# Token attention with the general key's share added on VectorE, a reordered start, and another split of the expert scatters

### Which function is being tuned?

```
def tok(x, general_token, W_qkv, b_qkv, W_proj, b_proj, ln_g, ln_b):   # x: 4 x 512 x 256, 16 heads of 16
    gt = layernorm(general_token @ W_proj + b_proj, ln_g, ln_b)         # the same for all 4 batches
    kv_in = concatenate([x, gt], axis=1)                                # 513 rows
    q, k, v = split_heads(kv_in @ W_qkv + b_qkv)
    attn = softmax(einsum('bhqd,bhkd->bhqk', q, k) * hd ** -0.5)
    out = einsum('bhqk,bhkd->bhqd', attn, v)
    return merge_heads(out) @ W_proj + b_proj
h = tok(x, ...)
h = h + relative_attention(layernorm(h), ...)
z = layernorm(h)                                                         # 2052 tokens
topk_idx, topk_w = gate(z)                                               # 8 of 32 experts, weights
final = sum over the 8 of topk_w * (silu(z @ wg[e].T) * (z @ wu[e].T)) @ wd[e].T
h = h + final + shared_mlp(z)
```

### Which lines change?

In token attention the general key no longer has its scores on TensorE, and its value no longer enters the output's PSUM sum. VectorE subtracts the row maximum from the general key's score (already there for the maxima), ScalarE exponentiates 128x16 numbers, and VectorE adds share and weighted value where the output is divided by its sums. All four first projections precede the general token's steps, which are interleaved with the first row scores; projected parts have four buffers instead of two. `PLACED` goes from 11 to 8, the last chunk's rows are scattered straight from SBUF (32 transfers of 104 rows instead of 24 of 128 and 8 of 32), the shared expert's output has 5 buffers instead of 6, and one output projection of the second stage comes after the ranking of pairs.

```diff
-PLACED = 11
+PT_WHOLE = (NCH - 1) * BLKP // 128
+PLACED = 8
 # PE, key_scores and weigh_values
-                        for p in range(2):
-                            m = nc.tensor.matmul(tb[i % 3][0:4, :], kg_op[:, 2 * grp + p, :],
-                                                 q_op[b % 2][:, 2 * grp + p, :], start=p == 0, stop=p == 1)
-                        m.then_inc(t_filled, 1)
...
-                    if c == 0:
-                        nc.tensor.matmul(ps_o[:], vg_blk[:, grp].rearrange("p j x -> p (j x)"), pg[:, G % 2, :],
-                                         start=True, stop=False)
 # PE, start
+                project(0, 0)
+                project(0, 1)
+                general_projected()
+                pe.wait_ge(w_high, 2)
+                pe.wait_ge(w_low, 2)
+                project(0, 2)
+                general_mean()
+                project(0, 3)
+                general_variance()
                 for m_ in range(LEAD):
                     row_scores(m_)
+                    if m_ in (0, 1):
+                        general_part(2 * m_)
+                        general_part(2 * m_ + 1)
+                    if m_ == 2:
+                        general_value()
+                    if m_ == 3:
+                        general_rows()
+                    if m_ == 11:
+                        value_bias()
 # ACT
                 def general_exponentials(G):
-                    nc.scalar.activation(pg[:, G % 2, :], tb[i % 3][0:4, :], ACT.Exp, scale=SCALE).then_inc(t_freed, 1)
+                    act.wait_ge(less_max, G + 1)
+                    if G >= 4:
+                        act.wait_ge(ctx_ready, G - 3)
+                    nc.scalar.activation(pg[:, G % 4, :], dg[:, G % 2, :], ACT.Exp, scale=SCALE).then_inc(gen_exp, 1)
 # DVE, end of maxima
+                        V.tensor_tensor(dg[:, G % 2].rearrange("p (e l c) -> p e l c", e=2, l=2),
+                                        gk_.rearrange("p c (l e) -> p e l c", e=2),
+                                        mx1[:].rearrange("p (e l c) -> p e l c", e=2, l=2),
+                                        ALU.subtract).then_inc(less_max, 1)
 # DVE, normalise
-                    V.reciprocal(rsum[:], heads[:, :, :, HD]).then_inc(recip_done, 1)
+                    p_g = pg[:, G % 4, :].rearrange("p (e l c) -> p c l e", e=2, l=2)
+                    dve.wait_ge(gen_exp, G + 1)
+                    V.tensor_tensor(psum[:].rearrange("p c (l e) -> p c l e", e=2),
+                                    heads[:, :, :, HD].rearrange("p c (l e) -> p c l e", e=2), p_g,
+                                    ALU.add)
+                    for e in range(2):
+                        m = V.tensor_tensor(pv[:]..., p_g[:, :, :, e]..., v_of..., ALU.mult)
+                    link(m)
+                    V.reciprocal(rsum[:], psum[:])
+                    link(V.tensor_tensor(pv[:], heads[:, :, :, 0:HD], pv[:], ALU.add))
...
-                                    heads[:, :, :, 0:HD], rsum[:].unsqueeze(3).to_broadcast([128, QC, 4, HD]),
+                                    pv[:], rsum[:].unsqueeze(3).to_broadcast([128, QC, 4, HD]),
 # GpSimd
+def scatter_last(nc, pool, moe):
+    c = NCH - 1
+    pool.wait_ge(moe.slotted, c + 1)
+    pool.wait_ge(moe.weighed, c + 1)
+    for b in range(B):
+        for k in range(TOPK):
+            nc.gpsimd.indirect_dma_start(moe.rows[:], bass.IndirectOffsetOnAxis(ap=moe.slot_i[:, c % 2, b, k:k + 1], axis=0),
+                                         moe.row[:, c % ROWBUF, b, :], None).then_inc(moe.last_scattered, 16)
 # second stage, chunk
-                    if 0 < c < NCH - 1:
-                        for j in range(tiles_after(c - 2) if c > 1 else 0, tiles_after(c - 1)):
-                            scatter_rows(nc, pool, moe, j)
-                    if c == NCH - 1:
-                        for j in range(tiles_after(NCH - 3), PLACED):
+                    if c > 0:
+                        for j in range(tiles_after(c - 2) if c > 1 else 0, min(tiles_after(c - 1), PLACED)):
                             scatter_rows(nc, pool, moe, j)
 # third stage
-                for j in range(PLACED, PT):
+                for j in range(PLACED, PT_WHOLE):
                     scatter_rows(nc, pool, moe, j)
+                scatter_last(nc, pool, moe)
-        ST, SY = PT, 6
+        ST, SY = PT, 5
```

More of the change, by code:

```diff
@@ L58, in tiles_after @@
 def tiles_after(c):
[L60 removed]
+    return (c + 1) * BLKP // 128
 CAP = TP + 128
@@ L83, in split_matmul @@
     return m
-CONST_PARTS = [("hm8", 8), ("hm16", 2 * H), ("m4", 4), ("sel", 128), ("rows", 8), ("mask4", PAIRS * 4),
-               ("mask16", PAIRS * H), ("diag", C), ("one", 1)]
+CONST_PARTS = [("hm8", 8), ("hm16", 2 * H), ("m4", 4), ("sel", 128), ("rows", 8), ("mask16", PAIRS * H), ("diag", C), ("one", 1)]
 CONSTS = sum(n for _, n in CONST_PARTS)
@@ L133, in token_attention @@
         k_op = [sb(f"k_op{i}", [128, PAIRS, N], F32R) for i in range(2)]
-        full = sb("full", [128, 2, N])
+        full = sb("full", [128, 4, N])
         split = sb("split", [128, 2, 2, N], F32R)
@@ L141, in token_attention @@
         probs = sb("probs", [128, 2, 4, N])
-        pg = sb("pg", [4, 2, N])
+        dg = sb("dg", [128, 2, 2 * 2 * QC])
+        pg = sb("pg", [128, 4, 2 * 2 * QC])
+        pv = sb("pv", [128, QC, 4, HD])
+        vg = sb("vg", [128, C])
         osb = sb("osb", [128, N])
+        psum = sb("psum", [128, QC, 4])
         rsum = sb("rsum", [128, QC, 4])
@@ L253, in jobs_at @@
             return at
-        FIRST = {1: ("P", 0, 2), 3: ("P", 0, 3), 4: ("V", 0, 0), 5: ("V", 0, 1), 6: ("G", 0, 1), 9: ("X", 0, 0)}
+        FIRST = {4: ("G", 0, 0), 5: ("V", 0, 0), 6: ("V", 0, 1), 9: ("X", 0, 0), 10: ("G", 0, 1)}
         LAST = [("S", 4 * B - 1, 0), ("C", B - 1, 0), ("C", B - 1, 1)] + [("O", B - 1, i) for i in range(3)]
-        JOBS = [("P", 0, 0), ("P", 0, 1), ("G", 0, 0)] + [FIRST[m] for m in sorted(FIRST)]
+        JOBS = [("P", 0, j) for j in range(4)] + [FIRST[m] for m in sorted(FIRST)]
         for n in range(END):
@@ L355, in _ @@
                                      ones[:].unsqueeze(1).to_broadcast([2, PAIRS, N])).then_inc(ones_loaded, 16)
+                store_part(0, 0)
+                store_part(0, 1)
+                spread_half(0, 0, (0,))
                 store_part(0, 2)
@@ L388, in split_part @@
                     eng.wait_ge(part_stored[s], 16 * n)
-                engine.tensor_copy(split[:, s, 0, :], full[:, s, :]).then_inc(part_high[s], 1)
+                engine.tensor_copy(split[:, s, 0, :], full[:, j, :]).then_inc(part_high[s], 1)
                 eng.wait_ge(part_high[s], n + 1)
-                engine.tensor_tensor(split[:, s, 1, :], full[:, s, :], f32(split[:, s, 0, :]),
+                engine.tensor_tensor(split[:, s, 1, :], full[:, j, :], f32(split[:, s, 0, :]),
                                      ALU.subtract).then_inc(part_split[s], 1)
@@ L443, in general_key @@
                     for c in range(QC):
-                        m = nc.tensor.matmul(jb[:, 8 * c:8 * c + 8], full[:, 0, 128 * c:128 * c + 128], kgb[:, t, :],
+                        m = nc.tensor.matmul(jb[:, 8 * c:8 * c + 8], full[:, 2 * t, 128 * c:128 * c + 128], kgb[:, t, :],
                                              start=True, stop=True)
@@ L590, in _, with general_projected, general_mean, general_variance @@
                 pe.wait_ge(w_low, 1)
-                project(0, 0)
-                project(0, 1)
                 gp = ps_o[:]
-                pe.wait_ge(loaded, 6 * 16)
-                for j in range(KC):
-                    for k in range(KC):
[L599 to L613, removed]
+                def general_projected():
+                    pe.wait_ge(loaded, 6 * 16)
+                    for j in range(KC):
+                        for k in range(KC):
+                            m = nc.tensor.matmul(gp[:, j:j + 1], w_proj[:, k, 128 * j:128 * j + 128],
+                                                 cols[:, GT + k:GT + k + 1], start=k == 0, stop=k == KC - 1)
+                    m.then_inc(gt_pe, 1)
+                def general_mean():
+                    pe.wait_ge(gt_dve, 1)
+                    for k in range(KC):
+                        m = nc.tensor.matmul(gp[:, 2:3], mean_all[:], g[:, k:k + 1], start=k == 0, stop=k == KC - 1)
+                    m.then_inc(gt_pe, 1)
+                def general_variance():
+                    pe.wait_ge(gt_dve, 3)
+                    for k in range(KC):
+                        m = nc.tensor.matmul(gp[:, 3:4], mean_all[:], g[:, 4 + k:5 + k], start=k == 0, stop=k == KC - 1)
+                    m.then_inc(gt_pe, 1)
+                def general_part(j):
+                    if j == 0:
+                        pe.wait_ge(gt_dve, 11)
+                        for s_ in w_loaded:
+                            pe.wait_ge(s_, 16)
                     for k in range(KC):
@@ L616, in _ @@
```

(82 more changed lines are left out.)

119 lines of the change are left out of this document (44 added, 75 removed).

### What does the profiler show before the change?

The page is one execution under the profiler, slowest core; times in us unless marked ns, Lnnn a source line. Parts: engine busy times, 40 slices in busy tenths (PEclk is TensorE's granted clock), DMA queues, the critical chain, the costliest instruction groups (busy, mean ns, idle before and its releaser), DMA issues. The chain is left out here.

```text
span 1148.9 us, 14843 instructions
## 1 busy us (share of the span) xinstructions
PE 920.8 (80%) x4077; PEld 558.4 (49%) x4077; DVE 541.9 (47%) x1275; ACT 426.8 (37%) x1060; POOL 481.2 (42%) x370
## 2 busy tenths in 40 slices
PE   4899999999999858998784813429999999999960
PEld 3543344444433345555452413318777766676640
DVE  4755655645673165597496713001444444343320
ACT  2145554444554522343232111104444444444430
POOL 4220020020000042413554745640688788878882
PEclk8778898878988865886675557659999999999985
DMA  6444033023000040003233346958688888998877
GB/s 155 127 158 115 2 93 113 2 88 98 3 2 3 1 139 0 8 8 91 83 112 121 108 123 240 295 130 321 121 146 153 147 147 147 148 150 151 143 109 153
DMA packets 86201, 127.96 MB, mean 111 GB/s; under 512 B 18089, under 2 KB 69417, under 8 KB 84395
## 3 DMA queue, kind: packets, MB, share of 16 engines
q0 software_dynamic: 30496, 44.95, 21.8%
q1 hardware_dynamic: 49402, 64.43, 20.6%
q10 hardware_dynamic: 6225, 17.63, 4.7%
HBM read 70.79 MB, written 67.79 MB: 121 GB/s over the span
## 5 line engine op out<-in xcount | busy, mean ns | idle before, releaser
L873 DVE TENSOR_REDUCE a_mx<-a_mb 128x1 f32<-128x512 f32 x256 | 163.2, 685 | 123.6 <-PE a_mb L457 121.4
L1200 POOL DMA_INDIRECT moe_rows<-m_prow,m_pslot x136 | 138.7, 1020 | 123.2 <-DMA m_pslot<-moe_tok_slot 75.4
L2186 POOL DMA_INDIRECT moe_sum<-e_y,e_rows x108 | 167.6, 1552 | 37.8 <-issue 22.9
L2057 PE MATMUL e_gu<-e_w_all,e_xT 128*128 x648 | 169.9, 385 | 0.5 <-DVE e_xT L2259 0.5
L701 ACT ACTIVATE a_probs<-a_tb 128x512 f32<-128x512 f32 x256 | 135.8, 591 | 90.6 <-PE a_tb L483 89.5
L2265 DVE SCALAR_TENSOR_TENSOR e_hid<-e_gu,e_rows,e_silu 128x128 f32<-128x128 f32 x162 | 56.9, 351 | 138.4 <-ACT e_silu L2151 94.3
L2057 PEld LDWEIGHTS e_gu<-e_w_all,e_xT 128*128 128x128 f32 x648 | 110.1, 189 | 9.6 <-issue 0.7
L2186 POOL DMA_INDIRECT out<-e_y,e_rows x54 | 83.9, 1554 | 65.7 <-ACT e_y L2163 55.4
L2076 PE MATMUL e_y<-e_w_all,e_hidT 128*128 x324 | 96.8, 381 | 0.0
L2259 DVE COPY e_xT<-e_x 128x256 f32<-128x256 f32 x162 | 68.7, 425 | 43.0 <-PE e_x L2046 36.7
L457 PE MATMUL a_mb<-a_k_op,a_q_op 48*128 48x512 f32 x256 | 84.3, 533 | 4.4 <-DVE a_mx L873 3.9
(11 more groups left out here) (312 smaller groups left out, 1434.7 us busy)
## 6 DMA issues: line engine op xcount, KB each, us to landing
e_rows<-moe_rows SPq DMA_DIRECT2D x162, 146.0 KB
e_w_all<-in_w_exp ACTq DMA_DIRECT2D x8, 1536.0 KB
a_parts<-a_split SPq DMA_DIRECT2D x16, 512.0 KB, 2.8
a_q_op<-a_parts SPq DMA_DIRECT2D x96, 64.0 KB, 2.6
a_k_op<-a_parts SPq DMA_DIRECT2D x84, 64.0 KB, 2.3
moe_rows<-in_fill SPq DMA_DIRECT2D x33, 146.0 KB, 5.3
out<-moe_sum POOLq DMA_DIRECT2D x8, 520.0 KB, 9.7
moe_tok<-m_row SPq DMA_DIRECT2D x5, 468.0 KB
```

Source lines behind the costliest of these rows:

```text
L873: V.tensor_reduce(mx[:, G % 2, e, pl, c:c + 1], mb[i % 3][:], AX_X, ALU.max).then_inc(m_freed, 1)
L1200: nc.gpsimd.indirect_dma_start(moe.rows[:], bass.IndirectOffsetOnAxis(ap=moe.pslot[0:n, j % PBUF, k:k + 1], axis=0), moe.prow[0:n, j % PBU ...
L2057: m = nc.tensor.matmul(ps_gu[n % 2][:, 0:2 * INNER], xT[:, n % 3, 128 * k:128 * k + 128], w_all[:, bass.ds(e, 1), 2 * INNER * k:2 * INNER ...
L2186: nc.gpsimd.indirect_dma_start((out, acc, acc2)[n % SUMS][:], bass.IndirectOffsetOnAxis(ap=rows[:, n % XBUF, C + E:C + E + 1].bitcast(I32) ...
```

### How long did it take before?

| | |
|---|---|
| time, median of 3 runs | 1166.88 us (1161.35 to 1178.32) |
| profiled execution | 1150.76 us, span 1148.9 us |
| busy, share of the span | PE 80%, PEld 49%, DVE 47%, ACT 37%, POOL 42% |
| TensorE granted clock, mean | 0.817 |
| token attention | to about 400 us |
| second stage | to about 700 us |
| third stage | from 700 us to the end |

### Faster or slower?

Change in run time: -2.5%.

The changed kernel takes 1137.62 us, the median of 10 runs (1113.18 to 1143.55), beside 1160.39 us for 10 runs of the kernel before (1141.89 to 1178.32). The ratio is 0.975, 95% interval 0.964 to 0.987. Medians here are of all runs; ratios with an interval use only runs within 1.5% of the fastest of the same kernel, so the two can differ by a per cent. The profiled execution took 1126.87 us.

The account below looks back on a forecast made before the run. Token attention was taken to run at TensorE's pace (busy 191 of 200 us). Gains of 20 + 5 + 8 = 33 us off 1166.9 us gave 1134 us, between 1108 and 1158 us.

Parts of the forecast that it names:

- The main term: Token attention: TensorE sheds the general key's scores and the general value's product in 16 groups, a net gain of 20 us.
- the start: At the start of token attention, projections fill a wait for the general token's chain: an estimated gain of 5 us.
- the hand-over to the experts: Experts' stage: starting near 682 instead of 701 us brings the loop forward by some 8 us, not the full 19.
- the sum: Token attention: about 31 us off TensorE in 16 groups, about 10 us taken back, leaving a gain of 20 us.
- The 10 us taken back: Token attention: VectorE's four operations hold the only job bank about 1.5 us longer; TensorE wants it later in some 12 groups.
- the scatters still fit: Experts' stage: 72 scatters instead of 48, 90 us to about 772 us, end before the loop, which began at 806 us.
- The prediction's own rival: Moved scatters crowd shared-expert transfers, loop 25 us later, job bank stalls eat TensorE's gain: about 1192 us; chance of slower 0.05.

### Why was the prediction right in sum, and which of its terms were wrong?

The prediction was 1134 us; 1137.6 was measured. It took 33 us off 1166.9 us, the median of three runs; measured were 22.8 us off 1160.4, the median of ten, so 6.5 us of the closeness are a lower start. The main term was right in place and sign. Two smaller ones, the start and the hand-over to the experts, had the wrong sign.

**The main cause: token attention ends 26 us earlier, since TensorE has less to do there and is granted a higher clock.** Seven traces with the new token attention end it at 389 to 405 us (mean 395), four with the old one at 410 to 435 (mean 421), with no overlap. With the new token attention and the old later stages the kernel took 1129.9 us beside 1153.7, and 1130.4 beside 1155.5 on another chip, by the medians as much as the whole change gave. The ratios with an interval say less: 0.987 (0.980 to 0.995) for the second pair and 0.975 (0.964 to 0.987) for the whole change, which overlap, and the fastest of 15 runs of the kernel before took 1125.7 us, 1 us more than the fastest of this half. The new later stages with the old token attention took 1155.4 us beside 1155.5 (ratio 1.013, 1.000 to 1.025) and, on another chip, 1174.7 beside 1153.3: no gain there, at best none lost. So the gain arises in token attention; that all of it does is shown by the medians only.

**The size of that term: the sum was nearly right, and a higher clock came on top.** The sum took 31 us off TensorE by the busy time of the removed matrix products, and gave 10 back for VectorE's longer hold of the one side bank. From first to last exponential the stretch fell by 35 us, from 343 (334 to 354, four traces) to 308 (303 to 317, seven). The busy tables of the kernel before and the changed one (length, busy time of PE first, then PEld, DVE, ACT and POOL, granted clock, DMA share, GB/s):

```profile
62.00:396.00 334.00, 319.46 (x1491) 134.12 (x1489) 179.21 (x341) 169.49 (x320) 27.44 (x26) 0.86 0.19 56
...
68.00:376.00 308.00, 285.37 (x1427) 125.14 (x1429) 194.69 (x419) 163.97 (x319) 27.39 (x26) 0.88 0.19 57
```

TensorE's busy time times granted clock falls from 273 us (273 to 274 in the four traces) to 251 (250 to 252 in the seven), 22 us at full clock and 26 at the old mean clock of 0.83, where the sum had 31. The time that TensorE stands rises from 14 us (13 to 14.5) to 22 (21 to 23.5), where it had 10. At an unchanged clock that is 18 us net, where it said 20. The other 17 us come with the granted clock, 0.85 to 0.90 in the seven traces against 0.80 to 0.86 in the four (the ranges touch); the sum did not have that. Whether the lighter load of TensorE is what raises the clock was not isolated, nor was the general key taken out without the other edits of token attention.

The 10 us taken back came in size (8 us more standing), but not where the prediction had them. The waits of TensorE in the changed kernel, 68 to 376 us (line that waited, what it waited for: us in all, times, longest), are these, and last the first of them in the kernel before, 62 to 396 us. L954 frees the bank after the division; L891, before L873, is the maximum of the row scores.

```profile
PE a_mb L456 <- DVE a_mx L891: 6.2, 16, 0.8
...
PE a_jb L83 <- DVEq L954: 1.7, 5, 0.6
...
PE a_jb L515 <- DVEq L954: 0.8, 2, 0.4
...
PE a_mb L457 <- DVE a_mx L873: 1.3, 4, 0.3
```

The division's bank is waited for in 2.5 us in all. VectorE's longer work shows rather in the row scores' maxima, 6.2 us, where the kernel before waited 1.3 us on the corresponding line.

**The start: predicted 5 us earlier, came 5 us later.** The step that failed was that projections put ahead would only fill a wait. They stand in the same in-order queues as the general token's chain. The square root of that chain ran at 20.8 us before and runs at 31.0 us now, because ScalarE issues the loads of the key operand first (from 23.0 to 29.0 us); the matrix products that depend on it stand among the row scores on TensorE at 33.6 us, so that later row scores queue behind them. The first exponential moved from 62.0 to 68.2 us (all traces: 61.8 to 64.5 against 68.1 to 68.8). With the general steps ahead of the row scores again, and nothing else changed, it came at 63.3 us, at the same granted clock of 0.61 between 30 and 62 us.

**The end of token attention: 4 us that the prediction did not have.** From the last exponential to the end the old code needs 14 to 16 us, the new one 18 to 20. The busy tables show most of the reason, for the kernel before

```profile
396.00:410.00 14.00, 8.37 (x45) 4.57 (x40) 2.49 (x5) 2.15 (x4) 0.00 (x0) 1.00 0.00 0
```

and for the changed kernel

```profile
376.00:397.00 21.00, 14.28 (x48) 7.47 (x48) 3.34 (x9) 2.70 (x5) 0.00 (x0) 0.61 0.00 0
```

About the same TensorE work (45 and 48 records) is 8.4 us busy at a granted clock of 1.00 and 14.3 at 0.61. The other traces lie between, old code at 0.79 to 0.89, new at 0.61 to 0.73. VectorE's longer division of the last group adds 0.9 us (2.5 us busy in the first row, 3.3 in the second). What lowers the clock there was not isolated.

**The hand-over to the experts: predicted 8 us gained, 10 lost.** The prediction saw rightly that the second stage would no longer wait for scatters: the third stage starts 1 us after the last score instead of 27. It also sized the scatters rightly: 90 us for 72 of them, and they run from 638 to 730 us. The step that failed was "the scatters still fit", as if they only had to be done before the loop. While GpSimd sends them, VectorE and ScalarE stand, and TensorE behind them. Seven rows of the changed kernel's timeline show it:

```profile
663.08 0.19 PE L2073 MATMUL e_x<-m_half,m_cum 104*32 104x1 f16 x1
...
677.37 0.38 ACT L2173 ACTIVATE e_y<-e_gu 128x256 f32<-128x256 f32 x1 [16.41 <-issue]
...
697.67 0.14 DVE L2278 COPY e_counts<-e_x 32x1 f32<-32x1 f32 x1 [19.18 <-remote]
...
698.21 0.26 PE L2076 MATMUL e_x<-e_tiles,m_cst 32*32 32x1 f32 x2 [34.95 <-issue]
...
702.98 1.89 PE L2046 MATMUL e_gu<-m_shared_w,m_xt 128*128 128x256 f32 x8
...
731.80 0.38 ACT L2173 ACTIVATE e_y<-e_gu 128x256 f32<-128x256 f32 x1 [37.25 <-issue]
...
740.57 0.39 ACT L2173 ACTIVATE e_y<-e_gu 128x256 f32<-128x256 f32 x1 [0.46 <-ACT e_rows L2190]
```

VectorE's copy reads the counts that TensorE finished at 663.3 us and that nothing else stands before from 678.5 on; it runs at 697.7. TensorE's next product in order, at 698.2 us, reads what VectorE makes of that copy, so TensorE's 35 us are a wait for VectorE. ScalarE stands for 37 us, though the product it reads was there by 705, and goes on 2 us after the last scatter's end. After that it takes a new tile every 2.8 us; the tile before took it 54 us (677.4 to 731.8). The shared expert thus lasts from 637 to 780 us. With the scatters held back behind it, it took 52 us, with the same loads and stores. The sign stood in the kernel before: there ScalarE's longest stand in this stage was 25.6 us with 48 scatters (20 to 31 in the four traces with 48), and it is 35 to 37 us in the five traces with 72.

```profile
771.98 0.38 ACT L2112 ACTIVATE e_y<-e_gu 128x256 f32<-128x256 f32 x1 [25.55 <-remote]
```

Before, 48 scatters stood in this stage and 24 in the wait ahead of it; now all 72 stand in the stage, and the time of 24 scatters (24 x 1.27 = 30 us) moved from one to the other. From the last score to the loop the old split needs 133 to 135 us in four traces, the new one 143 to 145 in five. With the 24 scatters put back into the second stage of the changed kernel it was 137, and the kernel took 1124.0 us. On the same chip two kernels that differ from the changed one only in the order of a few steps of other stages, and so have the moved scatters, took 1133.6 us and, in a single run, 1129.4. So, as an estimate from these, the change would have given some 5 to 10 us more without moving the scatters. The prediction's own rival, that the moved scatters delay the shared expert, was right here in its direction, with 10 us for the 25 that it named.

**The balance,** by means of the traces: token attention 26 us earlier (start +5, key scores -35, end +4); the second stage 250 us instead of 260, a gap of 10 that is not isolated, since the ranges overlap (240 to 261 against 254 to 264) and the order of ranking and projection, undone alone, gave 254; the hand-over +10. That is 26 us less, where the medians say 22.8. The prediction had 20 for the key scores, 5 for the start and 8 for the hand-over. What it got too much there and at the end of token attention (32 us) is about offset by two gains that it did not have, the clock (17 us) and the second stage (10), so its closeness is in part luck.

### What carries over to other kernels?

Split a stretch that TensorE bounds into three parts, its busy time times granted clock, the clock, and the time it stands, and compare several executions: this stretch varied by 20 us between two runs of the same code, and the clock gave 17 us where the removed work, less the new standing, gave 18. Before "it runs in the shadow" is written of transfers issued by GpSimd, look whether the engines beside them run at their usual pace: here ScalarE went from tile to tile in 2.8 us after the scatters, and once in 54 us during them. And a step put ahead in an in-order queue delays what stood there: ask for each engine's queue what the delayed chain feeds.

### What did the runs show of the hardware that was not expected?

VectorE stood for 19 us and ScalarE for 16 and 37 us at a time while GpSimd sent indirect transfers of 104 or 128 rows one behind another (0.96 to 0.99 us each, 0.30 between), though what they wait for had been done, in the longest stand for the last 27 us. By their mean share, the transfers do not fill the engines that carry them. The busy table of the changed kernel in two stretches of such standing (ahead of the last column, GB/s, stand granted clock and DMA share):

```profile
667.00:700.00 33.00, 1.79 (x8) 1.41 (x9) 1.02 (x5) 1.43 (x4) 25.15 (x26) 0.50 0.51 163
700.00:730.00 30.00, 4.87 (x20) 3.78 (x18) 0.62 (x3) 0.00 (x0) 22.88 (x24) 0.61 0.44 123
```

The DMA share is 0.51 and 0.44, where the undisturbed shared expert ran at 0.78. The Trainium skill, page "SBUF — State Buffer", section "SBUF: two separate sides", says that only the port pair that VectorE shares with GpSimd makes engines wait, and that TensorE and ScalarE never wait on anyone there. If that holds, that port is not what stops ScalarE here; these traces do not contradict the rule, but it does not account for the 37 us. What does was not found: the profile ends these waits with "remote" or "issue", which names no engine of this core. Shown is only that they go with the scatters, since the same shared expert without them takes 52 us. They do not go with every scatter. Two more stretches of the changed kernel, the first 12 us of its scatters and a part of the experts' loop:

```profile
638.00:650.00 12.00, 9.54 (x44) 7.52 (x43) 8.69 (x46) 2.99 (x6) 9.26 (x10) 0.91 0.98 366
...
800.00:1050.00 250.00, 230.62 (x1185) 176.29 (x1184) 100.96 (x263) 107.90 (x395) 201.50 (x131) 1.00 0.87 147
```

Beside the first ten scatters TensorE is busy 9.5 of 12 us, and in the loop 231 of 250 us beside 131 of GpSimd's scatters, there with 0.4 us between them on average.

SyncE is slow during the scatters as well: a fill of 128 spare rows took it 2.9 us on average in the kernel with the scatters held back (32 in 92.8 us; in the kernel before, 32 in 54.5 us), here in its timeline:

```profile
726.52 92.82 SPq L2022 DMA_DIRECT2D moe_rows<-in_fill  x32
```

It is not the transfer alone. In the records of the same trace a plain register move of SyncE between two fills takes 0.04 us at 727 us and again from 817 us on, and about 0.7 us from 739 to 813 us; the scatters last from 713 to 805 us. Whether ScalarE and VectorE are held up in the same way was not tested.

The granted clock of one and the same stretch lay between 0.80 and 0.86 in four executions of the same code, and its length followed, 354 to 334 us, with a product (length times clock) constant to 1.5%. The Trainium skill, page "TensorE: Matmul & The Clock Gate", section "What's actually happening", gives two levels, 1.2 and 2.4 GHz, and nothing between; the 0.61 at the end of token attention and the 0.80 to 0.90 here would then be shares of time at either. That agrees with these traces, which have stretches at each level, 1.00 at the end of token attention in the kernel before and 0.50 from 667 to 700 us in the changed one; a mean between can't show it by itself.
